# Spatial output weights and cross query weights joined into one product; degrees summed by halving additions

### What does this kernel compute?

```python
def sage_conv(x, edge_index, W_l, b_l, W_r):
    agg = segment_sum(x[src], dst)
    cnt = segment_sum(ones, dst)
    agg = agg / maximum(cnt, 1.0)[:, None]
    return agg @ W_l.T + b_l + x @ W_r.T
...
# spatial expert, idx_s chosen by the router; H = 8 heads of 64
att = softmax(q k^T);  o = att @ v
spatial_out = o @ out_w[idx].T + out_b[idx]
# temporal expert, causal
temporal_out = xt + (causal_attention(xt) @ pw[idx].T + pb[idx])
# cross attention: queries from the spatial, keys and values from the temporal output
q = (spatial_out @ Wq.T + bq) * HD ** (-0.5)
k = temporal_out @ Wk.T + bk
v = temporal_out @ Wv.T + bv
fused = (softmax(q k^T) @ v) @ cross_out_w.T + cross_out_b
x = x + fused
x = x + gelu(ln(x) @ mlp_w1.T + b1) @ mlp_w2.T + b2
```

### Which lines change?

Two changes are made together. First, the product of the selected spatial output weight and the cross query weight is computed on the chip between the spatial query and key products (`composite`: four tiles of 128 x 512, each 12 matmuls of 512 columns), evicted by VectorE, stored to memory (`wq_d`), and loaded back as the four weight units of one joined product `qo`, which takes the places of `us` and `qc`. The bias of the joined product comes from four multiplications and reductions on VectorE. The loads of the two weights (`w_two`), of the cross query weight in its own layout (`w_nat`) and of a bias row are new. The temporal input's split now comes during or after `qo` alone. Second, the degree sums are four halving additions, and the last of the three is moved behind the first chunk; clamping and inversion are separate steps. Three semaphore sets are merged to make room for the new ones.

```diff
-ORDER = ["g1l", "g1r", "g2l", "g2r", "qs", "ks", "vs", "us", "qc", "qt", "kt", "vt", "ut", "kc", "vc", "uc"]
+ORDER = ["g1l", "g1r", "g2l", "g2r", "qs", "ks", "vs", "qo", "qt", "kt", "vt", "ut", "kc", "vc", "uc"]
...
 # sync engine, the loads
             load_row(1, e_s + ROWB["vs"])
+            eng.dma_start(w_two[0], weights[ds(e_s * 16 + (S0 + 12), KC), :, :].rearrange("j p c -> p j c")
+                          ).then_inc(comp.in_, 16)
+            eng.dma_start(w_two[1], weights[C0:C0 + KC, :, :].rearrange("j p c -> p j c")).then_inc(comp.in_, 16)
             load_units(UNIT["qs"] + 2, 2, e_s * 16 + (S0 + 2))
+            eng.dma_start(us_row, row_bias[ds(e_s + ROWB["us"], 1), :].to_broadcast([128, D])).then_inc(comp.row, 16)
+            eng.dma_start(w_nat, weights[N0:N0 + KC, :, :].rearrange("j p c -> p j c")).then_inc(comp.row, 16)
             eng.dma_start(zt_d, ZT).then_inc(zt_st, 16)
-            load_units(UNIT["ks"], 8, e_s * 16 + (S0 + 4))
+            load_units(UNIT["ks"], 6, e_s * 16 + (S0 + 4))
+            eng.wait_ge(comp.ev, KC)
+            eng.dma_start(wq_d.rearrange("k p e -> p k e"), w_comp).then_inc(comp.st, 16)
+            load_units(UNIT["ks"] + 6, 2, e_s * 16 + (S0 + 10))
             eng.wait_ge(pj["qk"].a, 8)
             eng.wait_ge(zt_st, 16)
             load_heads(KS_)
-            load_units(UNIT["us"], 4, e_s * 16 + (S0 + 12))
-            load_units(UNIT["qc"], 4, C0)
+            eng.wait_ge(comp.st, 16)
+            for m in range(4):
+                u = UNIT["qo"] + m
+                eng.wait_ge(w_split, 2 * u - 2)
+                eng.dma_start(w_raw[:, u % 2, :].rearrange("p (k o) -> p k o", k=KC),
+                              wq_d[:, :, 128 * m:128 * m + 128].rearrange("k p o -> p k o")).then_inc(w_in[u % 2], 16)
...
             eng.wait_ge(sp["os"].lo, KC)
             eng.wait_ge(zt_st, 16)
             eng.dma_start(ZT, zt_d).then_inc(zt_in, 16)
-            eng.wait_ge(pj["u"].v, 4)
...
             for k in range(KC):
                 eng.wait_ge(sp["t"].val, k + 1)
                 eng.dma_start(xt_d[:, k, :], PB[:, k % 2, :]).then_inc((sp["t"].st0, sp["t"].st1)[k % 2], 16)
             load_units(UNIT["qt"], 4, e_t * 16 + T0)
...
 # tensor engine, the gather
                             if k == 0 and c:
-                                eng.wait_ge(*((deg.inv, (3, 3, 5, 1)[m]) if c == 1 else (A.dv, m + 1)))
+                                if c == 2:
+                                    eng.wait_ge(A.dv, m + 1)
+                                    eng.wait_ge(deg.free, 3)
+                                elif m >= 2:
+                                    eng.wait_ge(deg.free, 4 - m)
...
-                        if c == 0 and k in (3, 6, 9):
-                            d = k // 3 - 1
+                        if (c, k) in ((0, 4), (0, 7), (1, 7)):
+                            d = ((0, 4), (0, 7), (1, 7)).index((c, k))
                             at, count = DCH[d]
                             eng.wait_ge(deg.sum, d + 1)
...
+            def composite(k):
+                eng.wait_ge(comp.lo, 2)
+                if k >= 2:
+                    eng.wait_ge(comp.ev, k - 1)
+                dk = slice(128 * k, 128 * k + 128)
+                for j in range(KC):
+                    ins = three(ps[:, pair_bank(k), :], w_cut[0][0][:, j, dk], w_cut[1][0][:, j, dk],
+                                w_cut[0][1][:, j, :], w_cut[1][1][:, j, :], j == 0, j == KC - 1)
+                ins.then_inc(comp.ps, 1)
...
             product_cols(pj["qk"], UNIT["qs"], X0, pj["qk"].a, n0=0, k_ready=sp["s"].lo)
+            for k in range(KC):
+                composite(k)
             product_cols(pj["qk"], UNIT["ks"], X0, pj["qk"].a, n0=4)
...
             attend(KS_)
-            product_cols(pj["u"], UNIT["us"], X0, pj["u"].v, k_ready=sp["os"].lo)
-            product_cols(pj["qk"], UNIT["qc"], X1, pj["qk"].a, n0=8, k_ready=pj["u"].t,
-                         last=(pj["u"].v, 4))
+            product_cols(pj["qk"], UNIT["qo"], X1, pj["qk"].a, n0=8, k_ready=sp["os"].lo)
             product_cols(pj["qk"], UNIT["qt"], X0, pj["qk"].a, n0=12, k_ready=sp["t"].lo)
...
 # scalar engine
+            for m in range(4):
+                eng.wait_ge(w_used, UNIT["qs"] + m + 1)
+                eng.activation(QK[:, 0, m, :], flat(m % 2)[:, 0:T], ACT.Identity, bias=bcol_q[:, m:m + 1],
+                               scale=SCALE).then_inc(pj["qk"].a, 1)
+                if m in (1, 2):
+                    eng.wait_ge(comp.in_, 32)
+                    eng.activation(w_cut[0][m - 1], w_two[m - 1], ACT.Copy).then_inc(comp.hi, 1)
+            eng.wait_ge(comp.lo, 2)
...
 # vector engine, degrees
             def degrees(d):
                 lo, n = DCH[d]
-                eng.tensor_reduce(out=SA[:, lo:lo + n], in_=AT[0:P, :, lo:lo + n].rearrange("p h d -> p d h"),
-                                  op=ALU.add, axis=AX.X).then_inc(deg.sum, 1)
+                if d:
+                    eng.wait_ge(deg.sum, d)
+                part = part_sums[:, 0:5 * n].rearrange("p (h d) -> p h d", h=5)
+                sum_link(eng.tensor_tensor(part, AT[0:P, 0:5, lo:lo + n], AT[0:P, 5:10, lo:lo + n], ALU.add))
+                sum_link(eng.tensor_tensor(part[:, 0:2, :], part[:, 0:2, :], part[:, 2:4, :], ALU.add))
+                sum_link(eng.tensor_tensor(part[:, 0, :], part[:, 0, :], part[:, 1, :], ALU.add))
+                eng.tensor_tensor(SA[:, lo:lo + n], part[:, 0, :], part[:, 4, :], ALU.add).then_inc(deg.sum, 1)
...
             for s in range(NT):
                 remainder(s)
-                if s in (0, 2, 5):
-                    degrees((0, 2, 5).index(s))
-                if s in (4, 7, 9):
-                    inverse_degrees((4, 7, 9).index(s))
+                if s in (0, 3):
+                    degrees(s // 3)
+                if s == 5:
+                    at_least_one(0)
+                    inverse_degrees(0)
+                if s == 8:
+                    at_least_one(1)
+            degrees(2)
...
 # vector engine, the joined weights and their bias
+            for n in range(2):
+                eng.wait_ge(comp.hi, n + 1)
+                eng.tensor_tensor(w_cut[1][n], w_two[n], w_cut[0][n].bitcast(F32), ALU.subtract).then_inc(comp.lo, 1)
+            for k in range(KC):
+                eng.wait_ge(comp.ps, k + 1)
+                eng.tensor_scalar(w_comp[:, k, :], ps[:, pair_bank(k), :], 1.0, None, ALU.mult).then_inc(comp.ev, 1)
+            eng.wait_ge(comp.row, 32)
+            for m in range(4):
+                sum_link(eng.tensor_tensor(us_by, w_nat[:, m, :], us_row, ALU.mult))
+                sum_link(eng.tensor_reduce(out=bq_add[:, m:m + 1], in_=us_by, op=ALU.add, axis=AX.X))
...
-            cut_lo(sp["os"], lambda k: ZT[:, k, :], X0)
-            out_val(pj["u"], UNIT["us"], 0, X=X1)
-            scaled_bias(2, bcol_in[1])
+            cut_lo(sp["os"], lambda k: ZT[:, k, :], X1)
+            sum_link(eng.tensor_tensor(bq_add, bcol[:, 0:4], bq_add, ALU.add))
+            eng.tensor_scalar(bcol_q[:], bq_add, SCALE, None, ALU.mult).then_inc(biasq, 1)
             eng.wait_ge(zt_in, 16)
-            eng.wait_ge(pj["u"].t, 4)
             cut_affine(sp["t"], 2, 3, X0, stored=True)
```

More of the change, by code:

```diff
@@ L60 @@
 M0 = C0 + 16
-ROWB = dict(g1=0, g2=1, vs=2, vt=2 + NEXP, vc=2 + 2 * NEXP, uc=3 + 2 * NEXP, m2=4 + 2 * NEXP)
+N0 = M0 + 32
+ROWB = dict(g1=0, g2=1, vs=2, vt=2 + NEXP, vc=2 + 2 * NEXP, uc=3 + 2 * NEXP, m2=4 + 2 * NEXP, us=5 + 2 * NEXP)
 def bank_of(i):
@@ L245, in gnn_ffn_program @@
         b1g = rt[:, 40:44]
+        bq_add = rt[:, 44:48]
         eps_t = sb("eps_t", [128, 1])
@@ L307, in gnn_ffn_program @@
         YL = V
+        w_cut = [[R[:, 10000 + 4096 * p + 2048 * n:12048 + 4096 * p + 2048 * n].rearrange("p (j c) -> p j c", j=KC)
+                  for n in range(2)] for p in range(2)]
+        w_two = [F[:, 5000 + 2048 * n:7048 + 2048 * n].rearrange("p (j c) -> p j c", j=KC) for n in range(2)]
+        w_nat = F[:, 10000:12048].rearrange("p (j c) -> p j c", j=KC)
+        us_row, us_by = F[:, 12048:12560], F[:, 12560:13072]
+        w_comp = F[:, 15120:17168].rearrange("p (k e) -> p k e", k=KC)
         w1r = w_raw[:, 0, :]
@@ L314, in gnn_ffn_program @@
         RB = F[:, 19122:20372]
+        part_sums = F[0:P, 20372:22462]
         scaled = [F[:, 20372 + 418 * i:20790 + 418 * i] for i in range(2)]
@@ L380, in gnn_ffn_program @@
         x_in = [sem(f"x_in{i}") for i in range(3)]
-        deg = Sems(sem, "deg", "sum ps inv mem")
+        comp = Sems(sem, "comp", "in_ row hi lo ps ev st")
+        deg = Sems(sem, "deg", "lk sum ps free inv mem")
         sp = {n: Sems(sem, "cut_" + n, names) for n, names in
@@ L386, in gnn_ffn_program @@
               dict(g="ps a v", qk="a", v="ps v", u="a v t", uc="ps v", m1="a v t", m2="ps a v").items()}
-        A = Sems(sem, "att", "qin0 qin1 cut scores negmax exp tr hi lo pv inv ihi ilo bc bot post norm lk")
```

(87 more changed lines are left out.)

50 lines of the change are left out of this document (24 added, 26 removed).

### What does the profiler show before the change?

The page is one execution under the profiler, slowest core; times in us unless marked ns, Lnnn a source line. Parts: engine busy times, 40 slices in busy tenths (PEclk is TensorE's granted clock), DMA queues, the critical chain, the costliest instruction groups (busy, mean ns, idle before and its releaser), DMA issues.

```text
span 1753.9 us, 26547 instructions
## 1 busy us (share of the span) xinstructions
PE 1617.8 (92%) x9810; PEld 1371.8 (78%) x9810; DVE 1151.9 (66%) x1794; ACT 879.9 (50%) x1735; POOL 739.6 (42%) x604
## 2 busy tenths in 40 slices
PE   2788899699999999899999998999999997899997
PEld 1567877588788888788888997878888885678876
DVE  7999635711888888740078886158888886843333
ACT  3795322311887878522067773138878873301100
POOL 3122022145455435134478862473446556532431
PEclk9999899899999999899999998999999998899999
DMA  3000011132111120043312213121221120110111
GB/s 104 13 25 25 1 40 61 54 113 65 30 30 31 36 66 13 13 148 107 71 30 60 59 49 136 53 48 31 48 42 30 37 83 19 31 37 30 48 36 58
DMA packets 34276, 88.23 MB, mean 50 GB/s; under 512 B 6585, under 2 KB 7055, under 8 KB 33640
## 3 DMA queue, kind: packets, MB, share of 16 engines
q1 hardware_dynamic: 34152, 86.59, 18.3%
HBM read 43.04 MB, written 12.81 MB: 32 GB/s over the span
## 4 chain that ended last, share of the span: by engine, by line
PE 78%; DVE 7%; ACT 4%; POOL 4%; issue 3%; DMA 2%; DVEq 1%; SPq 0%; POOLq 0%; ACTq 0%
PE ps L963 12%; PE ps L710 12%; PE ps L711 12%; PE ps L712 12%; PE ps L944 11%; PE ps L929 7%; PE ps L930 6%; DMA w_raw<-in_weights 2%; PE ps L888 1%; PE ps L889 1%; PE ps L979 1%; POOL F L618 1%; ACT F L1136 1%; ACT F L1223 1%; PE ps L842 1%
## 5 line engine op out<-in xcount | busy, mean ns | idle before, releaser
L563 POOL TENSOR_TENSOR w_hi<-w_raw,zero 128x512 fp32r<-128x512 f32 x96 | 112.9, 1176 | 617.3 <-PE ps L712 348.9
L1149 ACT ACTIVATE R<-ps 125x500 fp32r<-125x500 f32 (+3 forms) x632 | 291.6, 508 | 146.8 <-PE ps L944 145.3
L1695 DVE TENSOR_REDUCE TB<-ps 125x1 f32<-125x1250 f32 (+4 forms) x240 | 299.4, 1262 | 83.0 <-PE ps L930 56.6
L1704 DVE TENSOR_TENSOR R<-ps,R 125x500 fp32r<-125x500 f32 (+3 forms) x632 | 323.8, 568 | 10.8 <-ACT R L1149 10.8
L1136 ACT ACTIVATE F<-ps,TB 125x1250 f32<-125x1250 f32 (+4 forms) x240 | 275.9, 1156 | 88.6 <-DVE TB L1695 88.6
L963 PE MATMUL ps<-R 125*128 125x252 f32 (+1 forms) x2080 | 288.9, 286 | 2.3 <-DVE F L1747 2.3
L944 PE MATMUL ps<-ident,F 125*125 125x125 f32 x2040 | 259.1, 274 | 8.1 <-ACT F L1136 7.1
L963 PEld LDWEIGHTS ps<-R 125*128 125x128 f32 x2080 | 255.9, 189 | 2.6 <-DVE R L1704 1.6
L710 PE MATMUL ps<-R,w_hi 128*128 128x512 f32 (+3 forms) x624 | 229.3, 367 | 25.6 <-POOL w_lo L578 15.3
L944 PEld LDWEIGHTS ps<-ident,F 125*125 125x125 f32 x2040 | 238.9, 189 | 11.3 <-ACT F L1136 10.9
L929 PE MATMUL ps<-R 128*125 128x512 f32 (+5 forms) x624 | 240.4, 386 | 5.2 <-DVE R L1704 4.1
(11 more groups left out here) (187 smaller groups left out, 2419.6 us busy)
## 6 DMA issues: line engine op xcount, KB each, us to landing
R<-F SPq DMA_DIRECT2D x96, 312.5 KB, 5.3
w_raw<-in_weights SPq DMA_DIRECT2D x96, 256.0 KB, 2.6
x_d<-F SPq DMA_DIRECT2D x10, 250.0 KB
zt_d<-F SPq DMA_DIRECT2D x1, 2500.0 KB, 9.8
F<-zt_d SPq DMA_DIRECT2D x1, 2500.0 KB, 12.0
xt_d<-F SPq DMA_DIRECT2D x4, 625.0 KB, 3.1
qc_d<-F SPq DMA_DIRECT2D x4, 625.0 KB, 4.7
F<-xt_d SPq DMA_DIRECT2D x1, 2500.0 KB, 9.5
```

The costliest lines, as they stand in the source:

```text
L563: return eng.tensor_tensor(to, a, zero[0:to.shape[0], :].to_broadcast(list(to.shape)), ALU.add)
L1149: eng.activation(probs_run(K, n, 0, part, lo, hi), ps[0:P, 3 * (n % 2) + bank, P * (lo - j0):P * (hi - j0)] .rearrange("p (c t) -> p c t", ...
L1695: ins = eng.tensor_reduce(out=ngm[0:P, 2 * (n % 2) + part:2 * (n % 2) + part + 1], in_=flat(n % 2)[0:P, at:at + P * blocks], op=ALU.max, a ...
L1704: eng.tensor_tensor(probs_run(K, n, 1, part, lo, hi), ps[0:P, 3 * (n % 2) + bank, P * (lo - j0):P * (hi - j0)] .rearrange("p (c t) -> p c ...
```

### How fast was the old version?

| what | value |
|---|---|
| median of three runs | 1756.99 us |
| the profiled execution's own time | 1755.7 us |
| its span | 1753.9 us |
| granted TensorE clock, mean | 0.972 |
| TensorE busy | 1617.8 us (92%) |
| VectorE busy | 1151.9 us (66%) |
| ScalarE busy | 879.9 us (50%) |
| GpSimd busy | 739.6 us (42%) |
| chain that ended last | PE 78%, DVE 7%, ACT 4%, POOL 4%, issue 3%, DMA 2% |

### Did it help?

The edit saved 1.5% of the run time.

| | before | changed |
|---|---|---|
| median | 1755.67 us (1753.51 to 1761.51, 4 runs) | 1729.86 us (1727.27 to 1730.55, 4 runs) |
| ratio, 95% interval | | 0.985 (0.9831 to 0.9869) |
| span of the profiled execution | 1753.9 us | 1725.5 us |
| TensorE busy, matmuls | 1617.8 us, 9810 | 1596.2 us, 9714 |

The change takes 25.8 us off the medians, 1.5%. The two profiled executions are 28.4 us apart, as the one after is the fastest of its four, at 1727.27 us; the profiles are read stage by stage here. The 96 matmuls that are fewer are 144 dropped and 48 added.

A forecast was written before the change was run, and what follows sets the result against it. TensorE, busy 92% of the span, was taken as the bound. From 1757 us, 16.5 us for the products and 9 us of degree waits came off, giving 1731.5; 0.5 us lost made it 1732 us, range 1723 to 1744.

The forecast's parts named there:

- The price of the two products: After the spatial attention one product of 144 matmuls dropped, 28.0 us; between spatial query and key 48 added, 11.5 us.
- the larger weight loads: Before the second query block: these loads share a 0.5 us loss with the temporal input's chain.
- The degree sums: In the gather: 9 us of TensorE's waits taken away, with four additions taking 4.3 us where a sum took 7.6 to 8.1.
- The third sum moves out of the first chunk's way: In the gather: moving the third degree sum helps take waits away, within the 9 us counted for degrees.
- The temporal chain: After the joined product: reload, scaling, stores, cut and weight loads hide behind one product, sharing a 0.5 us loss.
- The way to a slower kernel: After the joined product: chain stops TensorE some 25 us, clock falls to 0.72, about 1768 us; slower given 0.03.
- Nothing gained or lost by the clock: Whole kernel: TensorE's clock was counted as changing the time by nothing.

### Why was the prediction right, and which of its steps were not?

The change took 25.8 us off (1755.67 to 1729.86 us). It has two parts, which were also run alone: the joined product took 16.5 us off (1756.7 to 1740.2 us), the new degree sums 12.1 us (1756.7 to 1744.5 us).

The main cause of the gain is one product fewer on TensorE. The chip forms the product of the two 512 x 512 weights once, 48 matmuls, and saves a product over all 1,250 nodes, 144 matmuls. From the start of the products after the spatial attention to the first scores of the temporal attention TensorE took 141.97 us before and 113.74 us after, 28.2 us less. With the joined product's matmuls run twice, and nothing else added, that stretch took 141.25 us. So the matmuls were worth 27.5 us of it, and for the four evictions, the splits and the loads that went with the dropped product 0.7 us is left, less than this stretch varies between two profiles of the same products (142.0 and 140.7 us). The weights' product cost 10.9 us (96.69 against 85.78 us for the four products around it), and 11.2 us more when run twice.

**The price of the two products** had been forecast from the pace of TensorE in that stage, 195 ns a matmul and so 28.0 us, and by columns 11.5 us for the weights' product: measured 28.2 and 10.9 us. Reading the price at the stage's own pace worked because TensorE was busy in every microsecond there, before and after. Nothing was lost at the larger weight loads, for which part of 0.5 us had been allowed: the four products around them grew by 10.9 us, and the 48 matmuls themselves took 10.92 us.

**The degree sums** had been put at 9 us of waits. The size was short, and the sum of its parts was different. The waits fell by 7.0 us (8.9 to 1.9 us), but the gather, the graph network's sum over neighbours, shrank by 11.0 us (62.6 to 51.6 us). The other 4 us fit the clock, which the forecast had put at nothing. With the old sums TensorE stood still for 2.3 and 5.3 us in the first chunk. Its granted clock was 0.85 from 170 to 190 us and 0.80 from 190 to 200 us, so partly at the lower level of 1.2 GHz, and though it was busy for all of the latter it did 44 matmuls in these 10 us. With the halving additions at the same places it was granted 1.00, 2.4 GHz, and did 55. Both profiles with the old sums show this fall of the clock, and none of the six with the new ones. By these clocks it lasted some 10 us, of which about 2.4 us fell into waits; the other 7.6 us at half the pace cost 3.8 us, an estimate.

**"The third sum moves out of the first chunk's way"** was a reason that carried nothing once the sum was short. With the halving additions at the old places the gather took 50.6 us, against 51.6 us in the changed kernel, and the time was the same, 1729.3 us. What counted was that a sum takes 4.7 us (4.3 us had been forecast) and not 7.9 us. The move made the last clamp later: TensorE waited 1.9 us for it at the start of the third chunk, and without the move 1.0 us at the start of the second. The move without the additions was not run.

The Trainium skill, "VectorE: DVE Perf Modes", section "The perf-mode tier table", has `tensor_tensor` on float32 in SBUF at the 1x tier, 2293 ns for 2,048 elements; this trace agrees, with 2.29 us for 128 x 2,048 and 2.34 us for 125 x 2,090. The same table gives `tensor_reduce` the same tier. Here that holds for a reduction along adjacent elements, 0.69 us for 512, as an addition of 512 took 0.68 to 0.69 us. The strided sums over ten tiles took 7.6 to 8.1 us for 4,160 to 4,180 elements, 1.9 ns each against the 1.1 ns of the long additions, and there the measurement decides. Whether the stride or the short groups of ten make it so, no run separates.

**The temporal chain**, reload, scale, store, split and weight load behind one product instead of two, was thought to be nearly hidden, and it was, by a hair. In the changed kernel VectorE had the last remainder done at 765.35 us, and GpSimd the first unit of the temporal query weights:

```profile
764.94 1.31 POOL L583 TENSOR_TENSOR w_hi<-w_raw,zero 128x512 fp32r<-128x512 f32 x1 [23.41 <-DMA w_raw<-in_weights]
766.33 1.29 POOL L598 TENSOR_TENSOR w_lo<-w_raw,w_hi 128x512 fp32r<-128x512 f32 x1
```

at 767.62 us, while TensorE took it up at 768.15 us: 0.5 us of slack. The bias of that product is loaded still further back in the same queue, behind the stores of the temporal input, four weight units and the stores of the cross query. It came just in time:

```profile
779.76 0.17 DVE L1761 TENSOR_SCALAR bcol_q<-bcol 128x4 f32<-128x4 f32 x1 [14.41 <-DMA bcol<-in_qkv_bias]
...
779.97 1.31 ACT L1162 ACTIVATE F<-ps,bcol_q 128x1250 f32<-128x1250 f32 x1 [10.31 <-DVE bcol_q L1761]
```

The eviction ended at 781.28 us, and the block that writes the same banks started at 782.02 us, 0.7 us later. In the run in which only ScalarE's wait for the store was moved, the bias came at 783.73 us for a joined product that had started 2.4 us later, and TensorE waited 0.5 us, by the times of these steps for that bias. The way to a slower kernel, 25 us of idle time at this point, did not come about, but in one execution the end of the queue seems to have reached TensorE already.

**"Nothing gained or lost by the clock"** was wrong, in the degrees as said, and at a place that the forecast did not look at, the start of the spatial attention. ScalarE has a new wait, for the store of the joined weights, ahead of the spatial attention. That wait costs nothing by itself: the store was issued at 378.59 us and landed 4.2 us later. But with it the load of the exponential's table, 1.28 us, which before ran right after the last key eviction at 409.25 us, behind the value product, ran only once the first maximum was there, at 436.68 us, and stood between it and the first exponential. TensorE idled 3.18 us in place of 1.84 us, and its next ten transposes took 2.46 us in place of 1.36 us at a granted clock of 0.86 in the stretch where it had been 1.00. The spatial attention took 304.59 us, before 301.92 us, and with the wait moved ahead of the last key eviction 302.05 us. The longer wait comes with the late load every time, the lower clock does not: with the joined product's matmuls run twice TensorE waited the same 3.18 us at a granted clock of 1.00, its ten transposes took 1.35 us, and the attention took 303.9 us. The stretch is explained; the time of the run with the wait moved, 1729.9 us, does not show the 2.5 us. The Trainium skill, "ScalarE activation tables: per-element evaluation and per-set limits", section "What a function is on this engine", puts two functions of different sets 1283 ns apart; this trace agrees, with 1.28 us.

That the forecast of 1732 us came so close to 1729.9 us is in part luck, as its misses cancel. It had counted 16.5 us for the products and 9 us for the degrees, less 0.5 us. By the two profiles the products gave 17.3 us (28.2 less 10.9), the degrees 11.0 us, and 2.7 us were lost in the spatial attention: 25.6 us where 25 us had been counted. Differences of up to 1.6 us in stretches that the change doesn't touch come on top and vary from execution to execution.

### What carries over to other kernels?

Where two weights follow each other with nothing between them, and the rows streamed outnumber the size of the weights by much, their product can be formed on the chip: here 28.2 us were bought for 10.9 us. Price both at the pace that the stage's own rows show, and then ask what each engine's new wait comes ahead of (here one before the first exponential brought the table load onto the path) and what stood in the DMA queue behind the product that goes. A wait of TensorE in a dense stage can cost more than its length (7.0 us of waits and 11.0 us of gather here), and for a small reduction that it waits for, try the rewrite before the move: here the rewrite alone was enough.

### What was not expected of the hardware?

- A strided `tensor_reduce` over 4,160 to 4,180 elements took 7.9 us at the median, and four additions over 3,762 elements, each but the first waiting for the one before it, 4.7 us.
- Taking 7.0 us of waits out of the gather (8.9 to 1.9 us, the longest 5.3 us) made it 11.0 us shorter: with the old sums, the last of which TensorE got at 185.2 us, the granted clock was still 0.80 from 190 to 200 us, though it was busy in all of them.
- With one wait ahead of the first exponential its table load ran right after the last key eviction (409.25 us in the kernel before, 411.88 us with the store's wait moved); with a second wait there, for a store that had landed over 50 us before, it ran after the maximum (436.68 us).
